# Self-attention: queries and keys read back during the stage of q, k and v, with each half of the rows widened to 64

**Profile.** The page is one execution under the profiler, slowest core; times in us unless marked ns, Lnnn a source line. Parts: engine busy times, 40 slices in busy tenths (PEclk is TensorE's granted clock), DMA queues, the critical chain, the costliest instruction groups (busy, mean ns, idle before and its releaser), DMA issues. The chain is left out here.

```text
span 1247.7 us, 18742 instructions
## 1 busy us (share of the span) xinstructions
PE 1106.6 (89%) x6489; PEld 632.6 (51%) x6489; DVE 774.5 (62%) x1801; ACT 648.2 (52%) x729; POOL 266.5 (21%) x299
## 2 busy tenths in 40 slices
PE   5849999999999999986499999897549999999997
PEld 4724444434344334325389999696444344343433
DVE  7346888788888987608756666464982444444443
ACT  3305365366663665773333333222218877878784
POOL 1003111100010101115420000113702444444343
PEclk9956698698996988997799999888658999999998
DMA  4872112000110000005100000001446454544551
GB/s 145 230 142 53 53 27 53 15 18 22 27 27 1 2 1 1 2 1 178 47 0 0 0 0 0 11 1 55 110 119 136 115 122 119 122 112 122 124 130 51
DMA packets 34706, 77.74 MB, mean 62 GB/s; under 512 B 7906, under 2 KB 18786, under 8 KB 30434
## 3 DMA queue, kind: packets, MB, share of 16 engines
q1 hardware_dynamic: 34628, 76.72, 25.0%
HBM read 58.34 MB, written 11.53 MB: 56 GB/s over the span
## 5 line engine op out<-in xcount | busy, mean ns | idle before, releaser
L675 ACT ACTIVATE att_prob<-att_banks 128x1024 f32<-128x1024 f32 (+3 forms) x320 | 269.3, 895 | 207.8 <-PE att_banks L633 207.2
L1622 ACT ACTIVATE ffn_hid<-ffn_banks 128x1536 f32<-128x1536 f32 x171 | 239.6, 1449 | 54.7 <-PE ffn_banks L1575 54.7
L697 DVE TENSOR_REDUCE att_pmax<-att_banks 128x1 f32<-128x512 f32 x384 | 242.9, 684 | 36.8 <-PE att_banks L609 36.0
L609 PE MATMUL att_banks<-att_kst,att_qst 48*128 48x512 f32 (+3 forms) x640 | 230.0, 511 | 15.4 <-DMA att_kst<-scratch_qk_parts 7.6
L1636 DVE SCALAR_TENSOR_TENSOR keep_v<-ffn_banks,keep_b,keep_attn 128x512 f32<-128x512 f32 x128 | 96.1, 751 | 177.3 <-PE ffn_banks L1583 177.3
L609 PEld LDWEIGHTS att_banks<-att_kst,att_qst 48*128 48x128 f32 x640 | 109.0, 214 | 184.0 <-DVE att_pmax L697 105.9
L633 PE MATMUL att_banks<-att_qst,att_kst 50*128 50x512 f32 (+3 forms) x640 | 158.2, 438 | 17.0 <-DMA att_qst<-att_nrow 12.7
L1566 POOL TENSOR_TENSOR keep_v<-keep_v 128x512 f32<-128x512 f32 x96 | 123.0, 1281 | 211.9 <-DVE keep_v L1636 211.8
L647 PE MATMUL att_banks<-att_prob,keep_vh 128*32 128x512 f32 (+3 forms) x1280 | 165.1, 590 | 1.1 <-POOL att_prob L598 0.9
L1575 PE MATMUL ffn_banks<-keep_stack,keep_w 98*128 98x512 f32 x512 | 154.2, 423 | 3.9 <-PEq L108 3.6
L1575 PEld LDWEIGHTS ffn_banks<-keep_stack,keep_w 98*128 98x128 f32 x512 | 87.8, 191 | 113.2 <-ACT ffn_hid L1622 60.1
(11 more groups left out here) (218 smaller groups left out, 1487.1 us busy)
## 6 DMA issues: line engine op xcount, KB each, us to landing
keep_attn<-scratch_gates SPq DMA_DIRECT2D x128, 256.0 KB, 4.5
scratch_qk_parts<-qkv_parts SPq DMA_DIRECT2D x64, 128.0 KB, 2.4
att_qst<-scratch_qk_parts SPq DMA_DIRECT2D x32, 128.0 KB, 3.0
att_kst<-scratch_qk_parts SPq DMA_DIRECT2D x32, 128.0 KB, 3.1
keep_stack<-route_th SPq DMA_DIRECT2D x32, 128.0 KB, 2.3
qkv_x<-in_x SPq DMA_DIRECT2D x4, 512.0 KB, 6.6
att_kst<-scratch_qk_parts SPq DMA_DIRECT2D x32, 64.0 KB, 3.1
att_qst<-scratch_qk_parts SPq DMA_DIRECT2D x32, 64.0 KB, 3.1
```

The lines of the kernel that those rows point to most:

```text
L609: return pe.matmul(banks[:, bank, 0:width], qst[rows, at(query(g, h, qb * P), P)], kst[rows, at(key(g, h, c * CH), width)], start=True, st ...
L675: act.activation(prob[:, k % plan.SLOTS, heads, off:CH], banks[:, 2 * pair:2 * pair + 2, off:CH], ACT.Exp, scale=SCALE).then_inc(exp_done, 1)
L697: return dve.tensor_reduce(out, banks[:, bank, 0:width], AX.X, ALU.max)
L1622: act.activation(hid[:, first:first + len(own), :], banks[:, A + UB * (j % 2):A + UB * (j % 2) + len(own), :], ACT.Gelu).then_inc(gelu_don ...
```

**Timings so far.**

- time, median of 3: 1255.08 us
- the profiled execution: 1249.37 us, span 1247.7 us
- TensorE busy: 1106.6 us (89%)
- VectorE busy: 774.5 us (62%)
- ScalarE busy: 648.2 us (52%)
- GpSimd busy: 266.5 us (21%)
- moved by DMA: 77.74 MB
- stage of q, k and v: from the start to about 59 us
- self-attention: from about 59 us to about 550 us

**Reference program.**

```python
def _L0_attn_ref(x, w_qkv, w_out, b_out):
    q, k, v = jnp.split(jnp.einsum('btc,fc->btf', x, w_qkv), 3, axis=-1)
    # each to (batch, 16 heads, 2048, 16)
    att = jnp.einsum('bhqd,bhkd->bhqk', q, k) * D ** (-0.5)
    att = jnp.where(causal, att, -inf)
    att = jax.nn.softmax(att, axis=-1)
    out = jnp.einsum('bhqk,bhkd->bhqd', att, v)
    return jnp.einsum('btc,oc->bto', out, w_out) + b_out

x = x + _L0_attn_ref(_layernorm(x), w_qkv, w_out, b_out)
x = x + cross_attention(_layernorm(x), ctx_1024, ...)
x = x + mixture_of_experts(_layernorm(x), ...)
```

**Modification.** The key and query tiles are allocated ahead of the stage of q, k and v. GpSimd fills both with zeros there (memset), writes the tile of ones, sends the two rows of ones into the key tile by DMA, and, as chunks of stores complete, issues the reads of keys for chunks 0 to 2 and of queries for chunks 0 and 1, all four groups in one DMA for each piece. SyncE reads the last chunk of keys at the start of attention, and queries of chunks 2 and 3 where it did before, group by group. The scratch tensor's axes are reordered to suit. Each head's half now has 64 rows: 48 of data, 14 of zeros, and the two extra rows at 62 and 63; so the first pass runs over 62 rows and the second over 64. To make room, the stage normalises x in the tile that later holds attention's output, and the ring of parts to be stored has 4 slots for 5.

```diff
--- before.py
+++ after.py
@@ -38,8 +38,9 @@
 HR = 2
 HALF = P // HR
 KROWS = 3 * HD
-QROWS = KROWS
-MROWS = QROWS + 2
+QROWS = HALF - 2
+MROWS = HALF
+GC = HG // HR * CH
 L = 1601
 LB = (L + P - 1) // P
@@ -191,18 +192,19 @@
 def phase_qkv(nc, io, keep):
     with Phase(nc, "qkv") as ph:
-        x = ph.sb("x", [P, NB, D])
+        x = keep["attn"]
         w = ph.sb("w", [P, KD, 3 * D])
         wh, wl = ph.sb("wh", [P, KD, 3 * D], F32R), ph.sb("wl", [P, KD, 3 * D], F32R)
         ident = keep["ident"]
         xh, xl = ph.sb("xh", [P, KD, T], F32R), ph.sb("xl", [P, KD, T], F32R)
-        SLOTS = 5
+        SLOTS = 4
         parts = ph.sb("parts", [P, SLOTS, 2, CH], F32R)
+        ones = ph.sb("ones", [2 * NC * NG * GC // CH, CH], F32R)
         banks = ph.ps("banks", [P, 8, CH])
         ln = LayerNorm(ph, "ln")
         turn = Turn(ph, "turn", (banks[:, 0, :], banks[:, 1, :]), ident)
-        ident_in, w_in, wh_done, w_split, qk_ready, hi_ready, lo_ready, v_blank, v_ready, v_out, v_out_act = map(ph.sem, (
-            "ident_in", "w_in", "wh_done", "w_split", "qk_ready", "hi_ready", "lo_ready", "v_blank", "v_ready", "v_out", "v_out_act"))
+        ident_in, w_in, wh_done, w_split, qk_ready, hi_ready, lo_ready, blank, v_blank, v_ready, v_out, v_out_act = map(ph.sem, (
+            "ident_in", "w_in", "wh_done", "w_split", "qk_ready", "hi_ready", "lo_ready", "blank", "v_blank", "v_ready", "v_out", "v_out_act"))
         x_in = [ph.sem(f"x_in{c}") for c in range(NC)]
         stored = [ph.sem(f"stored{n}") for n in range(SLOTS)]
         GF = HG * HD
@@ -235,15 +237,30 @@
                     g = 2 * (ft % KD) + half
                     for r in range(HR):
                         first = half * GF + r * HF
-                        sp.dma_start(io["qk_parts"][ft // KD, g, c, r].rearrange("a p t -> p a t"),
+                        sp.dma_start(io["qk_parts"][ft // KD, c, r, :, g].rearrange("a p t -> p a t"),
                                      parts[first:first + HF, n % SLOTS, :, :].bitcast(F32)).then_inc(stored[n % SLOTS], 16)
             for s in range(SLOTS):
                 sp.wait_ge(stored[s], 2 * HR * 16 * len(range(s, NQ, SLOTS)))
         @block.gpsimd
         def _(pool):
+            pool.memset(keep["kst"][:, :].bitcast(F32), 0.0).then_inc(blank, 1)
+            pool.wait_ge(blank, 1)
+            pool.memset(keep["qst"][:, :].bitcast(F32), 0.0).then_inc(blank, 1)
+            pool.wait_ge(blank, 2)
+            pool.memset(ones[:, :].bitcast(F32), 1.0).then_inc(blank, 1)
+            pool.wait_ge(blank, 3)
+            for r in range(HR):
+                pool.dma_start(keep["kst"][r * HALF + QROWS:r * HALF + MROWS, :].bitcast(F32).rearrange("a (n t) -> a n t", t=CH),
+                               ones[:, :].bitcast(F32)).then_inc(keep["loaded"]["ones"], 16)
             pool.memset(keep["v"][:, :, :], 1.0).then_inc(v_blank, 1)
             pool.wait_ge(v_blank, 1)
+            for c in range(NC - 1):
+                for n in range(c * FT, (c + 1) * FT):
+                    pool.wait_ge(stored[n % SLOTS], 2 * HR * 16 * (n // SLOTS + 1))
+                load_pieces(pool, io, keep, "k", c)
+                if c < 2:
+                    load_pieces(pool, io, keep, "q", c)
         @block.vector
         def _(dve):
@@ -347,6 +364,35 @@
 def chunk_order():
     return [(g, qc) for qc in range(NC) for g in range(NG)]
+Q_PIECES, K_PIECES = (0, 1, 0), (0, 0, 1)
+def key(g, h, t):
+    return (t // CH) * (NG * GC) + g * GC + (h // HR) * CH + t % CH
+def query(g, h, t):
+    return (t // CH % 2) * (NG * GC) + g * GC + (h // HR) * CH + t % CH
+def load_pieces(eng, io, keep, name, c, g=None):
+    which, groups, column = ("q", "k").index(name), slice(0, NG) if g is None else slice(g, g + 1), (query, key)["qk".index(name)]
+    first = column(groups.start, 0, c * CH)
+    for r in range(HR):
+        for piece, part in enumerate((Q_PIECES, K_PIECES)[which]):
+            row = r * HALF + piece * HD
+            eng.dma_start(keep[name + "st"][row:row + HD, first:first + (groups.stop - groups.start) * GC].bitcast(F32)
+                          .rearrange("p (g n) -> p g n", n=GC),
+                          io["qk_parts"][which, c, r, part, groups].rearrange("g (d h) t -> d g (h t)", h=HG // HR))\
+                .then_inc(keep["loaded"][name][c if g is None else 2 + g], 16)
 class Plan:
@@ -490,9 +536,7 @@
     plan = Plan()
     with Phase(nc, "att") as ph:
-        GT = HG // HR * T
-        GC = HG // HR * CH
-        qst, kst = ph.sb("qst", [P, 2 * NG * GC], F32R), ph.sb("kst", [P, NG * GT], F32R)
+        qst, kst, loaded = keep["qst"], keep["kst"], keep["loaded"]
         vh = keep["v"]
         prob = ph.sb("prob", [P, plan.SLOTS, HG, CH])
         osb = ph.sb("osb", [P, 2, CH])
@@ -505,27 +549,17 @@
         nrow = ph.sb("nrow", [2 * NU, 2, P], F32R)
         ident, future, junk = keep["ident"], ph.sb("future", [P, CH]), ph.sb("junk", [P, 2, CH], BF16)
         wout = ph.sb("wout", [P, KD, D])
-        ones = ph.sb("ones", [2 * NG * GT // CH, CH], F32R)
         banks = ph.ps("banks", [P, 8, CH])
         S, O, RING = 0, 4, (5, 6, 7)
-        wout_in, wout_split, ones_set, ones_in, future_in, blank, ring_ready, ring_read, nm_high, nm_top, nm_split, \
+        wout_in, wout_split, future_in, blank, ring_ready, ring_read, nm_high, nm_top, nm_split, \
             s_ready, exp_done, masked, pv_done, o_copied, rden_ready = map(ph.sem, (
-                "wout_in", "wout_split", "ones_set", "ones_in", "future_in", "blank", "ring_ready", "ring_read", "nm_high", "nm_top", "nm_split",
+                "wout_in", "wout_split", "future_in", "blank", "ring_ready", "ring_read", "nm_high", "nm_top", "nm_split",
                 "s_ready", "exp_done", "masked", "pv_done", "o_copied", "rden_ready"))
         nm_in = [ph.sem(f"nm_in{p}") for p in range(2)]
-        part_in = [ph.sem(f"part_in{g}") for g in range(NG)]
         chunks, tiles, steps, ring = plan.chunks, plan.tiles, plan.steps, plan.ring
-        PARTS_IN = HR * 4 * 16
+        PIECES = HR * len(Q_PIECES) * 16
         ROWS_IN = HR * 16
-        def key(g, h, t):
-            return (t // CH) * (NG * GC) + g * GC + (h // HR) * CH + t % CH
-        def query(g, h, t):
-            return (t // CH % 2) * (NG * GC) + g * GC + (h // HR) * CH + t % CH
         def rows_of(h, n):
@@ -546,29 +580,8 @@
         @block.sync
         def _(sp):
-            def load(g, c):
-                q_cols, k_cols = slice(query(g, 0, c * CH), query(g, 0, c * CH) + GC), slice(key(g, 0, c * CH), key(g, 0, c * CH) + GC)
-                for r in range(HR):
-                    q, k = io["qk_parts"][0, g, c, r], io["qk_parts"][1, g, c, r]
-                    for dst, cols, row, src, n in ((qst, q_cols, 0, q, 2), (kst, k_cols, 0, k, 1), (qst, q_cols, 2 * HD, q, 1),
-                                                   (kst, k_cols, HD, k, 2)):
-                        rows = slice(r * HALF + row, r * HALF + row + n * HD)
-                        sp.dma_start(dst[rows, cols].bitcast(F32),
-                                     src[0:n].rearrange("a (d h) t -> (a d) (h t)", h=HG // HR)).then_inc(part_in[g], 16)
-            load(0, 0)
+            load_pieces(sp, io, keep, "k", NC - 1)
             sp.dma_start(future[:, :], io["future"]).then_inc(future_in, 16)
-            for g in range(1, NG):
-                load(g, 0)
-            sp.wait_ge(ones_set, 1)
-            for r in range(HR):
-                sp.dma_start(kst[r * HALF + QROWS:r * HALF + MROWS, :].bitcast(F32).rearrange("a (n t) -> a n t", t=CH),
-                             ones[:, :].bitcast(F32)).then_inc(ones_in, 16)
             sp.dma_start(wout[:, :, :], io["woutT"].rearrange("(k p) f -> p k f", p=P)).then_inc(wout_in, 16)
             for ci, (g, qc) in enumerate(chunks):
                 sp.wait_ge(ring_read, ring["rows", ci] + 1)
@@ -577,14 +590,12 @@
                     sp.dma_start(qst[r * HALF + QROWS:r * HALF + MROWS, own:own + 2 * CH].bitcast(F32)
                                  .rearrange("a (n t) -> a n t", t=P),
                                  nrow[r * NU:(r + 1) * NU, ci % 2, :].bitcast(F32)).then_inc(nm_in[ci % 2], 16)
-                if qc + 1 < NC:
-                    if qc >= 1:
-                        sp.wait_ge(s_ready, 2 * (plan.last_step[ci - NG] + 1))
-                    load(g, qc + 1)
+                if 1 <= qc < NC - 1:
+                    sp.wait_ge(s_ready, 2 * (plan.last_step[ci - NG] + 1))
+                    load_pieces(sp, io, keep, "q", qc + 1, g)
         @block.gpsimd
         def _(pool):
-            pool.memset(ones[:, :].bitcast(F32), 1.0).then_inc(ones_set, 1)
             pool.wait_ge(wout_in, 16)
             pool.tensor_copy(keep["wouth"][:, :, :], wout[:, :, :]).then_inc(wout_split, 1)
             pool.wait_ge(wout_split, 1)
@@ -604,7 +615,11 @@
             def max_tile(u, bank):
                 ci, qb, c, width, h = tiles[u]
```

(15 more changed lines are left out.)

**Effect.** The kernel now needs 2.1% more time.

The changed kernel takes 1283.72 us (median of four, 1275.18 to 1287.73) against 1254.9 us (median of four) on the same chip: a ratio of 1.0207, 95% interval 1.0168 to 1.0246. It is slower by 29 us, and outside the predicted range of 1225 to 1276 us.

A forecast was written before the change was run, and what follows sets the result against it. It took DMA to bound the stage of q, k and v, then two idle waits and TensorE, partly at 1.2 GHz, to bound attention. 1255 + 13 (start) - 22 (width) = 1246 us, range 1225 to 1276.

The forecast's parts named there:

- The wider halves give time back through TensorE's clock: Attention: 62 or 64 rows grant 2.4 GHz more often, a quarter of about 85 us slow, 22 us saved with edges.
- The reads lengthen the stage by 20 to 35 us: Stage of q, k and v: 7.9 MB of early reads take 46 us, about 10 us free; it ends 20-35 us later.
- The start was to be 13 us worse on balance: Stage of q, k and v plus attention's opening: longer stage against removed waits, put at 13 us worse.
- Waits of 20 us: Attention's opening: TensorE's idle times of 7.6 us for first keys and 12.7 us for rows of maxima both vanish.
- 7 us added for the mask tile: Attention's opening: the mask tile the maxima need lands behind one more set of keys, about 7 us.
- the 15 us named for maxima done ahead of the second wait: Attention's opening: 48 maxima had been done before the second wait, worth about 15 us.
- The strongest way to the other side: Whole kernel: width does nothing to the clock and reads crowd the stores, about 1270 us; slower given 0.4.

**Why the prediction was wrong.**

The main cause of the slowdown is that 7.9 MB of reads were moved into a stage that already kept its DMA engines busy for over 0.9 of the time while it stored (0.91 to 0.94 from 30 to 50 us). The kernel takes 1283.7 us; with the reads alone put back into attention it takes 1244.2 us, and its stage of q, k and v ends at 79.4 us instead of 118.7. The kernel before takes 1255 us. The waits that the change was to remove were 7.6 and 12.7 us; in their place stands one of 15.4 us for the mask tile, which now queues behind the last chunk of keys. The prediction had the width of the halves right. What broke it is the start, put at 13 us worse; it was 47 us worse.

**The wider halves give time back through TensorE's clock: right, and of the right size.** Forecast was 22 us. In the kernel before, TensorE was at 1.2 GHz for up to 10 us on end although busy all the time (at 395 to 400 us it was busy for 5.00 us of 5, granted clock 0.50; at 485 to 495 us for 10.00 of 10, at 0.50 and 0.53). With 62 and 64 rows in the array, 14 of each half zeros, attention spent 82 us at 1.2 GHz instead of 162. With the rows alone set back to 48 and 50, it spent 189 us there, and the kernel took 1302.4 us, 19 us more (22 us by the ratios to the kernel before). The 22 us were a quarter of some 85 us of slow stretches that were to be lifted in part; in fact the slow time fell by 80 us, nearly all of that, and gave back a quarter of it, so two guesses made up for each other. The zeros add no columns and no matmuls; what they change is how many rows of the array each matmul occupies. The Trainium skill ("TensorE: Matmul & The Clock Gate", Part 1, on the clock gate) says that the gate has two ratios only and follows how busy the engine is; the windows agree on the two levels, 0.50 and 1.00 wherever nothing changes inside a window, and the kernels with 48 and with 62 rows show that time spent busy is not all of it.

**The reads lengthen the stage by 20 to 35 us: right in kind, too small.** Their own time on the engines was put at 46 us and was 46.7; about 10 us of it were to find the engines free. The stage was 39.3 us longer for them.

**The start was to be 13 us worse on balance: wrong, and this is the step that failed.** With the width taken back and all else kept, the kernel took 47 us more than the kernel before (1302.4 against 1255.5), so the start cost 47 us. Its terms were these:

- The fill was given no price at all, and this is the larger part of the miss. GpSimd's memset of 13.75 us held up a VectorE instruction on 4 columns for 8.00 us, the next memset another group, and one more memset the second chunk's normalisation for 3.38 us. The first matmul moved from 8.71 to 23.08 us, and the first product came 17.5 us late. With the reads put back, and the fill kept, the stage still ended 19.8 us later than in the kernel before. The 2.3 us beyond the 17.5 came later, beside waits for a slot in the ring of four for five, which no run has alone.
- The reads cost 39.3 us, where 20 to 35 were allowed: 12 us more than the middle.
- Waits of 20 us were struck out, and 7 us added for the mask tile, a gain of 13 us on balance. The mask tile's wait grew by 8.2 us, from 7.2 to 15.4. The gain is known only roughly. The stage of the kernel with narrow halves was 61.1 us longer, and the kernel 47 us, which leaves 14 us; but TensorE's idle time in attention fell only by 5 us in the profiles, from 41.2 to 35.9. So this term was about right or somewhat too good.

The 13 us do not follow plainly from the terms either. 20 to 35, plus 7, less 20, is 7 to 22 us; the 15 us named for maxima done ahead of the second wait have no place in it, and with them taken off too it would be -8 to 7. The trace has 29 of these matmuls ahead of that wait, and not 48. With the measured terms the spans add up: 59.1 us for the longer stage, less 28.3 for attention (the width and the waits together), plus 0.8 elsewhere, is 31.6 us.

**The strongest way to the other side: half right.** It gave 1270 us, if the width did nothing and the reads crowded the stores. The reads did crowd the stores and the width helped, but the fill stood in neither sum. With the width taken back the kernel took 1302.4 us, and not 1270.

That a TENSOR_SCALAR waits for a memset on GpSimd to end was shown by size: with the fill cut into 24 memsets of 1024 columns, the same instruction took 0.64 us, TensorE began at 11.39 us, and attention started 9.4 us sooner. The Trainium skill ("GPSIMD Engine Reference", Specifications) says that GpSimd shares its SBUF interfaces with VectorE and contends with VectorE instructions in a two-port mode or with two SBUF inputs, and "VectorE: DVE Perf Modes" (Mode 2×_2P) says that tensor_scalar on SBUF operands is one that uses both read ports. The trace agrees: TENSOR_SCALAR was held up, BATCH_NORM_STATS2 and RECIPROCAL, under the same memsets, were not.

That a DMA issued from GpSimd's queue is no way round a full set of engines is also what "DMA: Bandwidth & Descriptors" of the Trainium skill says (Issuing engines are not separate DMA queues): DMAs started by any engine run on the same 16 and interleave. The trace agrees: in the changed kernel, from 66 to 118 us, 70.3% of the engines' time went to GpSimd's queue, 28.7% to SyncE's.

**What to carry to other kernels.**

Price every byte that is moved to an earlier stage by that stage's DMA share, and not by the wait it removes: at a share above 0.9, each MB read early cost about 5 us here (39.3 us for 7.9 MB), and the wait it was to remove came back in part behind another transfer. Price a large memset on GpSimd by the VectorE instructions it can hold up; put it where VectorE is idle, or cut it into pieces. Where TensorE is busy without a gap and still at half clock, occupying more rows of the array with zeros is worth a trial of its own: with its fill, and the rows of ones sent early, it took the kernel from 1255 to 1244 us.

**What the runs showed of the hardware.**

- TensorE's granted clock depends on how many rows the matmuls occupy. With the same matmuls, columns and order, attention had 162, 173 and 189 us at 1.2 GHz in three kernels with 48 and 50 rows, and 82 to 102 us in four with 62 and 64. Nothing here tells where between 48 and 64 it turns.
- A VectorE TENSOR_SCALAR on 128x4 elements took 8.00 us under a memset of GpSimd of 13.75 us, 0.64 us under memsets of 1024 columns, and 0.17 us with none. BATCH_NORM_STATS2 (1.41 us for four) and RECIPROCAL (0.18 us) took the same with and without a memset beside them.
- Rows of 4 KB read into SBUF by GpSimd's queue took the 16 engines 46.7 us for 7.9 MB, some 168 GB/s, as SyncE's did before (170 GB/s), while the stage's stores alone ran at 260 to 270 GB/s.
